# Moving value-output chunks into the attention tile loop of a fused cross-attention and expert layer, and a residual add from TensorE to VectorE

### Which function is being tuned?

```python
# x: (2, 512, 128), context: (2, 77, 128), 16 heads of 64, 8 experts of width 512, all float32
x = x + xattn(layernorm(x), context)       # gamma, beta inside xattn
x = x + ffn(layernorm(x))
def xattn(xn, ctx):
    q = split(xn @ W_q) * 64 ** -0.5; k, v = split2(ctx @ W_kv)
    return merge(softmax(q @ k.T) @ v) @ W_out
def ffn(x):
    probs = softmax(x @ Wg + bg); top_v, top_i = top_k(probs, 2)
    top_v = top_v / (top_v.sum(-1) + 1e-6)
    return sum_e combine_e * ((silu(x @ W1[e] + b1[e]) * (x @ W3[e] + b3[e])) @ W2[e] + b2[e])
```

### What was edited?

- Of the six groups of vo only the first three (the first batch's) stand ahead of the attention tiles. The fourth, fifth and sixth follow the attend of tiles 0, 1 and 2, on TensorE and on ScalarE.
- The score products of tiles 2 and 3 stand before and after the last pair of value outputs (voT 4 and 5), and these two take banks 7 and 6 in turn, no longer banks 0 and 1. The transposes for xnT 2 (second batch) come ahead of the vo groups, and so does the exponential of tile 1.
- The load of b_2 and GpSimd's iota, which overwrite parts of the same memory, wait for the last voT group, no longer for the last vo group.
- In the tail TensorE's four products of the identity with x2 are gone. VectorE adds x2 to the sum in PSUM, where ScalarE copied that sum; ScalarE still issues the store.

```diff
-        stage += [("vo", i) for i in range(EARLY_VO)] + [("xnT", 2)] + [("vo", i) for i in range(EARLY_VO, len(vo_groups))]
+        stage += [("xnT", 2)] + [("vo", i) for i in range(EARLY_VO)]
...
             stage += [("y", k) for k in pair if k not in Y_OWN]
+            if t + EARLY_VO < len(vo_groups):
+                stage += [("vo", t + EARLY_VO)]
...
-        OWN = {("vT", 1): 3, ("vT", 2): 4, ("voT", 4): 0, ("voT", 5): 1}
+        OWN = {("vT", 1): 3, ("vT", 2): 4}
...
-            sp.wait_ge(st_free, slot[("vo", len(vo_groups) - 1)] + 1)
+            sp.wait_ge(st_free, slot[("voT", len(h_groups) - 1)] + 1)
...
# ScalarE
+            exps(1)
...
+            act.wait_ge(st_mm, slot[("xnT", 2)] + 1)
+            empty_xnT(2, stage_bank(("xnT", 2))).then_inc(st_free, 1)
+            for i in range(EARLY_VO):
+                empty_vo(i)
...
                 exps(t + LAG_T)
                 empty_y(t)
+                if t + EARLY_VO < len(vo_groups):
+                    empty_vo(t + EARLY_VO)
...
-            act.wait_ge(own_mm, 2)
-            act.activation(xn[:, TB:T, :], OWN_AT[1].rearrange("p (t d) -> p t d", d=P), ACT.Copy).then_inc(o_ok_2, 1)
...
# VectorE
+            dve.wait_ge(own_mm, 2)
+            dve.tensor_tensor(xn[:, TB:T, :], x2[:, TB:T, :], OWN_AT[1].rearrange("p (t d) -> p t d", d=P), ALU.add).then_inc(o_ok_2, 1)
...
# TensorE
-                if t in (1, 2):
-                    pe.wait_ge(st_free, slot[("vT", 2) if t == 1 else ("voT", 5)] + 1)
+                if t == 1:
+                    pe.wait_ge(st_free, slot[("vT", 2)] + 1)
...
             value_out(2)
+            score_mm(2)
             value_out(4)
-            score_mm(2)
+            score_mm(3)
...
-                    ins = pe.matmul(own_at(t), back_to[:, n, t * P:(t + 1) * P], y_sb[:, j % YR, :], start=(n == 0 and t == 0),
+                    ins = pe.matmul(own_at(t), back_to[:, n, t * P:(t + 1) * P], y_sb[:, j % YR, :], start=(n == 0 and t % TB == 0),
...
-            for i in range(len(vo_groups)):
+            tokens_T(2, open_stage(("xnT", 2))).then_inc(st_mm, 1)
+            for i in range(EARLY_VO):
                 value_chunks(i)
-                if i == EARLY_VO - 1:
-                    for t in range(3, LEAD):
-                        score_mm(t)
-                    tokens_T(2, open_stage(("xnT", 2))).then_inc(st_mm, 1)
...
-                if t == 0:
-                    pe.wait_ge(st_free, slot[("vo", len(vo_groups) - 1)] + 1)
                 attend(t, bank, range(CH))
+                if t + EARLY_VO < len(vo_groups):
+                    value_chunks(t + EARLY_VO)
...
-            for t in range(TB, T):
-                pe.matmul(own_at(t), ident[:, :], x2[:, t, :], start=(t == TB), stop=False, skip_group_check=True)
```

More of the change, by code:

```diff
@@ L553, in _ @@
                 elif t == 2:
-                    pool.wait_ge(st_free, slot[("vo", len(vo_groups) - 1)] + 1)
+                    pool.wait_ge(st_free, slot[("voT", len(h_groups) - 1)] + 1)
                     pool.iota(iota_n.rearrange("p (b t q) -> p b t q", b=B, t=TB), pattern=[[BANK, B], [1, TB], [TB, P]],
@@ L693, in empty_chunks, with empty_vo @@
                 act.activation(dst[:, g.start:g.stop, :], src[:, 0:len(g), :], ACT.Copy).then_inc(st_free, 1)
-            for i, (b, g) in enumerate(vo_groups):
+            def empty_vo(i):
+                b, g = vo_groups[i]
                 act.wait_ge(st_mm, slot[("vo", i)] + 1)
                 empty_chunks(("vo", i), g, vo[:, b])
-                if i == EARLY_VO - 1:
-                    exps(1)
-                    act.wait_ge(st_mm, slot[("xnT", 2)] + 1)
-                    empty_xnT(2, stage_bank(("xnT", 2))).then_inc(st_free, 1)
+            act.wait_ge(st_mm, slot[("xnT", 2)] + 1)
+            empty_xnT(2, stage_bank(("xnT", 2))).then_inc(st_free, 1)
+            for i in range(EARLY_VO):
+                empty_vo(i)
             def empty_pT(t):
@@ L1268, in open_stage @@
                     pe.wait_ge(s_sub, T if bank_of[key] >= 3 else T - 1)
-                if key[0] == "vT" and key in OWN:
+                if key in OWN:
                     emptied(OWN[key] + PB)
-                elif key in OWN:
-                    pe.wait_ge(s_sub, 1)
                 elif before[key]:
```

### Where does the old version spend its time?

The page is one execution under the profiler, slowest core; times in us unless marked ns, Lnnn a source line. Parts: engine busy times, 40 slices in busy tenths (PEclk is TensorE's granted clock), DMA queues, the critical chain, the costliest instruction groups (busy, mean ns, idle before and its releaser), DMA issues.

```text
span 152.9 us, 4062 instructions
## 1 busy us (share of the span) xinstructions
PE 141.0 (92%) x1208; PEld 134.0 (88%) x1208; DVE 101.7 (66%) x313; ACT 77.3 (51%) x209; POOL 86.2 (56%) x106
## 2 busy tenths in 40 slices
PE   5998978889999999987988989999999999999991
PEld 5997857779998999986887889999999999999991
DVE  0529789969999996888686877347454364485441
ACT  3178483787464594940255223453675644634131
POOL 3542934395845787211785077777777777776000
PEclk9999999999999999999999999999999999999998
DMA  4999996140000002127967518987779776811343
GB/s 132 333 325 290 271 151 97 31 134 8 0 0 6 2 0 95 47 69 201 291 201 234 182 34 202 336 265 221 209 151 365 256 265 194 273 57 56 101 190 137
DMA packets 20013, 24.50 MB, mean 160 GB/s; under 512 B 3085, under 2 KB 11625, under 8 KB 19993
## 3 DMA queue, kind: packets, MB, share of 16 engines
q1 hardware_dynamic: 17952, 20.57, 47.3%
q0 software_dynamic: 1440, 2.82, 5.9%
q10 hardware_dynamic: 601, 0.87, 1.6%
HBM read 19.91 MB, written 4.33 MB: 159 GB/s over the span
## 4 chain that ended last, share of the span: by engine, by line
PE 76%; DVE 12%; ACT 5%; issue 2%; DMA 2%; DVEq 1%
PE psum L1407 23%; PE psum L1420 13%; PE psum L1469 9%; PE psum L1451 6%; PE psum L1176 3%; PE psum L1178 3%; PE psum L1177 3%; PE psum L1434 2%; DMA ctx_sb<-in_ctx_dram 2%; PE psum L1193 2%; ACT g_room L655 2%; PE psum L1210 1%; PE psum L1246 1%; DVE perm L935 1%; PE psum L1392 1%
## 5 line engine op out<-in xcount | busy, mean ns | idle before, releaser
L1407 PE MATMUL psum<-probT,w 128*128 128x128 f32 x368 | 45.2, 276 | 0.3 <-ACT probT L741 0.3
L1407 PEld LDWEIGHTS psum<-probT,w 128*128 128x128 f32 x368 | 43.0, 192 | 0.5 <-ACT probT L741 0.5
L752 ACT ACTIVATE prob<-psum,bias_col 128x128 f32<-128x128 f32 x92 | 26.3, 368 | 33.4 <-PE psum L1407 32.3
L1110 DVE SCALAR_TENSOR_TENSOR probT<-psum,bias_col,prob 128x128 f32<-128x128 f32 x92 | 26.1, 345 | 23.2 <-ACT prob L752 22.8
L585 POOL DMA_INDIRECT g_room<-xf_scratch,idx x22 | 22.1, 1003 | 17.6 <-DVE idx L1040 5.9
L1420 PE MATMUL psum<-w,probT 128*128 x184 | 24.6, 277 | 1.6 <-DVE probT L1110 1.6
L547 POOL TENSOR_TENSOR prob<-prob,rowsum 128x1232 f32<-128x1232 f32 x8 | 18.0, 2250 | 11.7 <-DVE rowsum L848 11.7
L1420 PEld LDWEIGHTS psum<-w,probT 128*128 128x128 f32 x184 | 22.4, 191 | 2.0 <-issue 2.0
L594 POOL DMA_INDIRECT y_scratch<-xnT,out_row x16 | 16.3, 1018 | 5.5 <-issue 4.0
L1469 PE MATMUL psum<-vo,probT 128*128 128x128 f32 (+1 forms) x160 | 19.3, 276 | 0.0
L1469 PEld LDWEIGHTS psum<-vo,probT 128*128 128x128 f32 (+1 forms) x160 | 18.5, 192 | 0.0
(11 more groups left out here) (181 smaller groups left out, 202.3 us busy)
## 6 DMA issues: line engine op xcount, KB each, us to landing
w<-in_L_ffn_W_dram SPq DMA_DIRECT2D x54, 256.0 KB, 5.4
early<-in_L_xattn_W_kv_dram SPq DMA_DIRECT2D x2, 512.0 KB, 5.9
y_scratch<-zero_rows SPq DMA_DIRECT2D x2, 512.0 KB, 8.7
x_sb<-in_x_dram SPq DMA_DIRECT2D x2, 256.0 KB, 4.8
early<-in_L_xattn_W_q_dram SPq DMA_DIRECT2D x1, 512.0 KB, 5.9
early<-in_L_xattn_W_out_dram SPq DMA_DIRECT2D x1, 512.0 KB, 8.3
early<-in_L_ffn_b_dram SPq DMA_DIRECT2D x1, 512.0 KB, 3.8
xf_scratch<-xf SPq DMA_DIRECT2D x2, 256.0 KB, 2.2
```

The costliest lines, as they stand in the source:

```text
L752: act.activation(silu[:, j % 2, c, :], psum[:, 2 * (j % 2), c * P:(c + 1) * P], ACT.Silu, bias=bias_col[:, 0, bass.ds(expert, 1), c]).then ...
L1110: dve.scalar_tensor_tensor(out=hT[:, j % 2, c, :], in0=psum[:, 2 * (j % 2) + 1, c * P:(c + 1) * P], scalar=bias_col[:, 1, bass.ds(expert[j ...
L1407: ins = pe.matmul(psum[:, 2 * (j % 2) + a, c * P:(c + 1) * P], w13[:, j % WR, a, c * P:(c + 1) * P], xt[:, j % XR, :], start=True, stop=True)
```

### How long did it take before?

| what | before |
|---|---|
| median of three runs | 154.48 us (154.41 to 155.7) |
| the profiled execution: its time, its span | 154.62 us, 152.9 us |
| TensorE busy | 141.0 us, 92% |
| VectorE, ScalarE, GpSimd busy | 101.7, 77.3, 86.2 us |
| mean granted clock of TensorE | 0.997 |
| chain that ended last | TensorE 76%, VectorE 12%, ScalarE 5% |
| from one tile's attend to the next (starts 34.18, 39.37, 44.58) | 5.2 us |
| VectorE busy from 35 to 50 us | 14.69 of 15 us |
| last reads back from DRAM, issue to landing | 3.3 to 4.6 us |

### What happened to the run time?

Change in run time: -0.55%.

| | before | after |
|---|---|---|
| median | 154.92 us (20 runs, 154.41 to 155.9) | 154.18 us (20 runs, 153.27 to 155.35) |
| ratio | | 0.9945, 95% interval 0.9927 to 0.9964 |
| span of the profiled execution | 152.9 us | 152.5 us |
| TensorE busy | 141.0 us | 141.6 us |
| VectorE, ScalarE, GpSimd busy | 101.7, 77.3, 86.2 us | 102.3, 76.9, 86.1 us |

The kernel is 0.55% faster, 0.85 us by the ratio (the medians differ by 0.74).

The account below looks back on a forecast made before the run. TensorE was taken to bound both changed places, before the first attend and in the tail. Gains of 0.7 + 0.5 = 1.2 us took 154.48 to 153.3 us, 8 times in 10 between 152.0 and 154.6.

Parts of the forecast that it names:

- the head's 0.7 us: Up to the attention tiles' end: 0.3 to 1.3 us gained, say 0.7, which routing and experts were expected to pass on.
- The first attend 2.7 us sooner: Ahead of the attention tiles: first attend near 31.5 us instead of 34.18, from a new order laid out from durations.
- the idle 1.29 us: Before the first attend: TensorE's 1.29 us wait as the third score product awaits the last voT copy; the change removes it.
- 1.35 us of transposes repaid in the loop: Attention tiles: three vo groups move behind three attends, so about 1.35 us of their transposes is paid there instead.
- Three bank stalls give back up to 1.0 us: Attention tiles: moved groups share two banks with y and pT; at 0.34 us a stall, three return up to 1.0 us.
- The steady run works without a gap: Attention tiles before the change: TensorE works without a gap, 5.2 us a tile, with VectorE nearly as full.
- 0.5 us from the tail: Tail: 0.89 us leave TensorE; add 0.69 against copy 0.60 us; VectorE's own sum comes first, so 0.5 us, not 0.8.

Follow-up runs that it names:

- the head's part: The changed kernel with the tail of before, so only the order of score products and vo groups changed: 154.33 us, ratio 0.9952 to the kernel before.

### Why was the prediction right, and which terms were off?

I had forecast 153.3 us from 154.48, 1.2 us faster, with 152.0 to 154.6 as the range and the likeliest outcome within 1%. The kernel measured 154.18 us, 0.55% or 0.85 us faster (0.56 to 1.13) beside 154.92 us for the kernel before in the same runs. Direction and range held, and so did the three forces of the mechanism: an earlier first attend, waits for banks in the loop, and a tail held by rows read back. The gain was somewhat smaller than forecast, and the head's 0.7 us came out near the measured 0.59 partly by luck, since the errors in its terms cancel.

**The main cause.** The new order ahead of the attends is what gains, some 0.7 us: in it the third score product no longer waits for the last copies of the value outputs. With all six vo groups (the transposes of the combined value matrix, four to a group at most) kept ahead of the first attend, the new order alone made the first attend 0.69 us earlier and the fourth 0.72, and the kernel, its tail changed as well, took 154.3 us, the time of the whole change (ratio to before 0.9948 against 0.9945). Moving three of the groups behind attends 0, 1 and 2 makes the first attend another 1.92 us earlier, 2.6 in all, and costs 2.05 us in the loop, because the groups are still done there and wait for banks there: it gains nothing (the fourth attend comes 0.13 us later with it). With all of the head's part and the old tail the kernel took 154.33 us, 0.74 us under the kernel before (0.43 to 1.05), and its trace has 0.58; the tail adds the rest, 0.32 us in the trace of the changed kernel.

- *The first attend 2.7 us sooner, nearly all of it the idle 1.29 us and the 1.35 us of transposes moved:* measured 2.6 us, counted from a common point behind the start-up, but made up otherwise. Of the idle 1.29 us only 0.69 were won, since the vo groups left in a row wait more for their banks; the three moved groups took 1.12 us of transposes and 0.8 us of such waits with them.
- *1.35 us of transposes repaid in the loop:* 0.23 us too much. The third group of a batch has two chunks, not four; at 0.11 us a transpose ten chunks are 1.12 us.
- *Three bank stalls give back up to 1.0 us, some 0.6 in the forecast:* the upper end was right. The tiles take 5.95, 5.97 and 5.69 us in place of 5.2; less the transposes (0.45, 0.45, 0.22 us) that leaves 0.9 us. With the same groups in a bank that VectorE had already read, the tiles took 5.48, 5.48 and 5.26 us and the kernel 153.13 us, 1.15 us under the changed one. Waits for two alternating banks were thus what the loop paid.
- *The steady run works without a gap:* wrong. The tiles without the waits are shorter than 5.2 us plus the added transposes (5.48 against 5.64 us), so the old loop had a hidden wait of some 0.15 us a tile. The profile drew it as eight transposes of the probabilities lasting 1.19 us where they last 1.04 unhindered, not as idle time. That is why removing the waits gave 1.4 us over three tiles and not 0.9.
- *0.7 us left of the head, passed on by routing and experts:* measured 0.59 us at the fourth attend and at the last expert, and, with the head's part alone, 0.58 at the store.
- *0.5 us from the tail, since VectorE's own sum hangs on rows read back from DRAM:* the mechanism is right, the size in doubt. With the tail's part alone the kernel took 154.59 us, 0.40 us under before (0.0 to 0.8). In the traces 0.32 us were won in the changed kernel and 0.61 us with the tail's part alone. Before, TensorE's 0.89 us of products with x2 ran while the rows were on their way from DRAM. With them gone, VectorE in the changed kernel waits 0.64 us for these rows, TensorE 0.2 us for the others, and VectorE takes up the last add 0.3 us after TensorE's last product. With ScalarE's copy back in the add's place, which leaves x2 out of the second batch's output, the way to the store shrank by only 0.23 us more, and then TensorE waited for the rows, 4.67 us from issue to landing.

The Trainium skill, in "PSUM — Partial Sum Buffer", "PSUM bank collisions raise a hardware error", has it that two engines must not touch one bank in the same partitions at once, whatever the columns, and must be kept apart by semaphores. No run here shows such a collision; what the traces show is the price of keeping apart: every refill of a bank waits for the whole of ScalarE's copy (0.60 us for 512 columns) before the transposes go on.

What stays open: whether the two parts add up. Alone they gave 0.74 and 0.40 us, together 0.85, with intervals of 0.3 to 0.4 us on either side. Open is also what the earlier transposes for xnT 2 and the earlier exponential of tile 1 bring within the new order.

### What carries over to other kernels?

When stages take turns in two banks, work that is moved between them can cost its own time plus a wait for the engine that empties the banks. Look for a third bank that is idle at that moment, such as one that a later product will write; here three moved groups of transposes put into such a bank were worth more (1.15 us) than the whole change (0.85 us). Before taking work off an engine in the tail, look at what runs beside it: if a transfer is in flight that ends just then, part of the time of the work becomes a wait for the transfer (0.3 to 0.6 us won here of 0.89 taken out). And judge a loop's waits by the length of its groups against their unhindered length, not by idle time alone.

### What did the runs show of the hardware that was not expected?

- Sixteen equal transposes at the start of the kernel, the same in every version, lasted 2.31 us (before), 2.89 (changed), 3.62, 2.21, 3.48, 3.62 and 2.88 us in seven profiled executions, and all that follows shifts with them. The common group that I count from starts between 14.02 and 15.24 us, a spread of 1.2 us, more than the change is worth. In the stretch from 5 to 6 us, TensorE began ten products in the kernel before and six in the changed one, at the same granted clock of 1.00 (the columns are stretch, length, busy time and count for each engine, granted clock, DMA share, GB/s; before first, then after):

```profile
5.00:6.00 1.00, 1.00 (x10) 1.00 (x9) 0.43 (x5) 0.00 (x0) 0.40 (x2) 1.00 0.91 304
```

```profile
5.00:6.00 1.00, 1.00 (x6) 1.00 (x5) 0.32 (x5) 0.00 (x0) 0.50 (x2) 1.00 0.89 300
```

  The ten transposes at the very start last 2.39 us, 0.24 each, and later ones take 0.11 us each from start to start. Twice the length would fit the lower of TensorE's two levels (1.2 and 2.4 GHz), left at another moment in each execution, but the granted clock of this stretch reads 1.00, the higher one, so the cause is not shown. The Trainium skill, in "TensorE: Matmul & The Clock Gate", "What's actually happening", says of the slow products at a kernel's start that their number varies from run to run; the seven durations agree.
- The read-back from DRAM that stands in the chain (256 KB, four of them in flight) takes another time in each execution: 2.96 us with the tail alone, where it is the first to land, and 3.96, 4.18, 4.22 and 4.67 us in the others. The tail moves with it: in the changed kernel, with all six groups ahead of the attends, and with the third bank, whose tails are the same, the rows landed 4.18, 3.93 and 4.14 us after TensorE's first product behind the last expert, and the last store was issued 2.59 us after the landing in all three.
